# Value matmuls with v2's high and low parts side by side, whole-chunk evictions of k2, one reciprocal a head

**Profile.** How to read it: one execution, slowest core, us unless ns; L and a number is a source line. 1 busy time by engine, 2 the same in 40 slices (tenths; PEclk the granted TensorE clock), 3 DMA queues, 4 the chain that set the end, 5 groups by cost and what they waited for, 6 DMA issues and landing times.

```text
span 345.0 us, 5390 instructions
## 1 busy us (share of the span) xinstructions
PE 324.3 (94%) x1956; PEld 299.8 (87%) x1957; DVE 259.6 (75%) x480; ACT 179.1 (52%) x293; POOL 179.0 (52%) x179
## 2 busy tenths in 40 slices
PE   0798999999999999999999999999999999999982
PEld 0698998788999999999999998999999878889761
DVE  4899999776558576976999286877687764668686
ACT  2832553242434355654333687779789862513610
POOL 5499794776777777300088534464467850110004
PEclk9999999999999999999999999999999999999999
DMA  7767636373453645873333461430335200000004
GB/s 278 278 204 265 238 129 233 110 258 116 148 176 100 229 148 182 280 235 126 123 123 122 112 185 25 108 92 18 105 106 169 94 30 0 1 2 0 2 0 182
DMA packets 18648, 46.01 MB, mean 133 GB/s; under 512 B 4048, under 2 KB 9024, under 8 KB 18624
## 3 DMA queue, kind: packets, MB, share of 16 engines
q1 hardware_dynamic: 14320, 38.56, 34.5%
q10 hardware_dynamic: 2096, 4.72, 4.0%
q0 software_dynamic: 2208, 2.42, 2.4%
HBM read 38.58 MB, written 3.96 MB: 123 GB/s over the span
## 4 chain that ended last, share of the span: by engine, by line
PE 82%; DVE 8%; POOL 4%; ACT 3%; issue 1%; DMA 1%; DVEq 0%; ACTq 0%; POOLq 0%
PE psum L491 23%; PE psum L493 23%; PE psum L492 23%; PE psum L630 5%; POOL w_lo L389 2%; PE psum L595 2%; PE psum L596 2%; PE psum L768 2%; DVE ffn_out L1423 1%; DVE pT_lo L1257 1%; ACT probs L895 1%; PE psum L504 1%; DMA rows<-x_rows 1%; PE psum L572 1%; DVE probs L1117 1%
## 5 line engine op out<-in xcount | busy, mean ns | idle before, releaser
L817 ACT ACTIVATE w_hi<-raw 128x1024 fp32r<-128x1024 f32 x56 | 58.5, 1052 | 16.6 <-PE psum L493 15.6
L491 PE MATMUL psum<-xT_hi,w_hi 128*128 128x384 f32 x192 | 64.9, 338 | 2.0 <-POOL w_lo L389 1.4
L433 POOL DMA_INDIRECT layer<-staged x48 | 55.0, 1146 | 22.1 <-issue 10.9
L493 PE MATMUL psum<-xT_hi,w_lo 128*128 128x384 f32 x192 | 64.5, 336 | 0.0
L492 PE MATMUL psum<-xT_lo,w_hi 128*128 128x384 f32 x192 | 64.5, 336 | 0.0
L389 POOL TENSOR_TENSOR w_lo<-raw,w_hi 128x1024 fp32r<-128x1024 f32 x19 | 48.7, 2574 | 26.0 <-ACT w_hi L817 24.2
L1030 DVE TENSOR_TENSOR w_lo<-raw,w_hi 128x1024 fp32r<-128x1024 f32 x37 | 49.5, 1344 | 8.8 <-ACT w_hi L817 8.5
L459 POOL TENSOR_SCALAR probs<-probs,row_inv 128x384 f32<-128x384 f32 x48 | 27.3, 586 | 38.2 <-DVE row_inv L1126 38.2
L867 ACT ACTIVATE yT_hi<-psum,bias 128x384 fp32r<-128x384 f32 x24 | 14.0, 582 | 58.9 <-PE psum L493 58.9
L491 PE MATMUL psum<-yT_hi,w_hi 128*128 128x384 f32 x128 | 43.2, 337 | 0.0
L493 PE MATMUL psum<-yT_hi,w_lo 128*128 128x384 f32 x128 | 43.0, 336 | 0.0
(11 more groups left out here) (175 smaller groups left out, 695.1 us busy)
## 6 DMA issues: line engine op xcount, KB each, us to landing
raw<-weights SPq DMA_DIRECT2D x56, 512.0 KB, 3.4
ffn_raw<-w_gate_up ACTq DMA_DIRECT2D x6, 512.0 KB, 4.6
layer<-picked SPq DMA_DIRECT2D x3, 576.0 KB, 7.2
rows<-x_rows SPq DMA_DIRECT2D x3, 512.0 KB, 4.1
k_hi<-k_hi SPq DMA_DIRECT2D x16, 96.0 KB, 3.1
k_lo<-k_lo SPq DMA_DIRECT2D x16, 96.0 KB, 3.2
ffn_raw<-w_down ACTq DMA_DIRECT2D x4, 352.0 KB, 5.5
out_rows<-rows SPq DMA_DIRECT2D x5, 256.0 KB, 2.0
```

The costliest lines, as they stand in the source:

```text
L433: pool.indirect_dma_start(layers[g], bass.IndirectOffsetOnAxis(ap=staged[b][:, 0, g:g + 1], axis=0), staged[b][:, 1, g:g + 1], None).then_ ...
L491: pe.matmul(out_ap, a_hi, b_hi, start=first, stop=False)
L493: return pe.matmul(out_ap, a_lo, b_hi, start=False, stop=last)
L817: act.activation(w_hi[:, r, :], raw[r][:], ACT.Copy).then_inc(hi_split, 1)
```

**Starting point.**

| | before |
|---|---|
| time, median of 3 runs | 346.21 us (346.03 to 347.14) |
| time of the profiled execution | 347.02 us, span 345.0 us |
| PE busy | 324.3 us (94% of the span) |
| DVE busy | 259.6 us (75%) |
| ACT busy | 179.1 us (52%) |
| POOL busy | 179.0 us (52%) |
| chain that ended last | PE 82%, DVE 8%, POOL 4%, ACT 3% |
| 203 to 289 us (attention slots), busy | PE 85.1, DVE 61.5, ACT 68.3, POOL 49.0 of 86 us |

**Reference program.**

```python
q = x @ wq.T + bq;  k = x @ wk.T + bk;  v = x @ wv.T + bv        # x: layernormed rows
q2 = (q @ wiq.T + biq).reshape(N, H, D).transpose(1, 0, 2)
k2 = (k @ wik.T + bik).reshape(N, H, D).transpose(1, 0, 2)
v2 = (v @ wiv.T + biv).reshape(N, H, D).transpose(1, 0, 2)
scores = jnp.einsum('hnd,hmd->hnm', q2, k2) * scale + mask[None]
attn = jax.nn.softmax(scores, axis=-1)
out = jnp.einsum('hnm,hmd->hnd', attn, v2)
x = x + out.transpose(1, 0, 2).reshape(N, F) @ wo.T + bo
# then x = x + ffn(layernorm(x)), with quantised activations and weights
```

**Patch.** The low and high parts of v2 of one head lie side by side as the 128 stationary columns, so that one matmul with the high part of the probabilities and one with the low part do for a head's values: the head's own 64 rows of the bank get the products of v2's high part, the other 64 those of its low part. VectorE adds the two halves in the output tail, with one instruction more and a wait on its own step. A chunk of k2 (two heads) is evicted in one instruction of 128 partitions on ScalarE and one on VectorE, into a staging tile `chunk`, of which there is one; SyncE then copies it with four DMAs of both parts into both halves of the tiles that the scores read. The next chunk's eviction waits until these DMAs have landed. VectorE takes one reciprocal of a head's three sums, and GpSimd's normalising waits for it. The tile of v2 has its parts in the order high, low, low, high for a pair of heads, so its evictions write with a stride.

```diff
-            k2_hi = [[sb(f"k2_hi{b}{e}", [P, N], F32R, attention) for e in range(2)] for b in range(2)]
-            k2_lo = [[sb(f"k2_lo{b}{e}", [P, N], F32R, attention) for e in range(2)] for b in range(2)]
+            chunk = sb("chunk", [P, 2, N], F32R, attention)
+            k2 = [[sb(f"k2_{b}{e}", [P, 2, N], F32R, attention) for e in range(2)] for b in range(2)]
...
-        v2_hi = sb("v2_hi", [P, NT, F], F32R)
-        v2_lo = sb("v2_lo", [P, NT, F], F32R)
+        v2 = sb("v2", [P, NT, KT, 4, D], F32R)
...
+        def by_head(ap):
+            return ap.rearrange("p (c e d) -> p c e d", e=2, d=D)
...
             def double_k2(c):
-                b = c % 2
-                for e in range(2):
-                    own, other = HALVES[e], HALVES[1 - e]
-                    sp.wait_ge(k2_hi_ready, 2 * c + e + 1)
-                    sp.dma_start(k2_hi[b][e][other, :].bitcast(F32), k2_hi[b][e][own, :].bitcast(F32)) \
-                        .then_inc(k2_doubled[b][e], 16)
-                    sp.wait_ge(k2_ready, 2 * c + e + 1)
-                    sp.dma_start(k2_lo[b][e][other, :].bitcast(F32), k2_lo[b][e][own, :].bitcast(F32)) \
-                        .then_inc(k2_doubled[b][e], 16)
+                sp.wait_ge(k2_ready, c + 1)
+                for e, own in enumerate(HALVES):
+                    for of in HALVES:
+                        sp.dma_start(k2[c % 2][e][of, :, :].bitcast(F32), chunk[own, :, :].bitcast(F32)) \
+                            .then_inc(k2_doubled[c % 2][e], 16)
...
             def normalise(h):
+                pool.wait_ge(inv_ready, h + 1)
                 for m in range(NT):
-                    pool.wait_ge(inv_ready, NT * h + m + 1)
...
-                    pe.matmul(bank[m][:, 0:N], q2[e][:, c, n], k2_hi[b][e][:], start=True, stop=False)
-                    pe.matmul(bank[m][:, 0:N], q2[e][:, c, n], k2_lo[b][e][:], start=False, stop=True) \
+                    pe.matmul(bank[m][:, 0:N], q2[e][:, c, n], k2[b][e][:, 0, :], start=True, stop=False)
+                    pe.matmul(bank[m][:, 0:N], q2[e][:, c, n], k2[b][e][:, 1, :], start=False, stop=True) \
                         .then_inc(scores_done, 1)
...
             def values(h):
-                first = h // 2 * 2 * D
-                width = D * (1 + h % 2)
+                e = h % 2
                 if h:
                     pe.wait_ge(o_ready, h)
                 pe.wait_ge(pT_ready, h + 1)
                 for c in range(NT):
-                    mm = three(bank[VALUES_BANK][0:width, 0:N], v2_hi[:, c, first:first + width],
-                               v2_lo[:, c, first:first + width], pT_hi[h % 2][:, c, :], pT_lo[h % 2][:, c, :],
-                               c == 0, c == NT - 1)
+                    both = v2[:, c, h // 2, 2 * e:2 * e + 2, :].rearrange("p q d -> p (q d)")
+                    pe.matmul(bank[VALUES_BANK][:, 0:N], both, pT_hi[e][:, c, :], start=c == 0, stop=False)
+                    mm = pe.matmul(bank[VALUES_BANK][:, 0:N], both, pT_lo[e][:, c, :], start=False, stop=c == NT - 1)
                 mm.then_inc(values_done, 1)
...
             def k2_head(c):
                 act.wait_ge(unit_done, unit(K2, c) + 1)
-                for e, of in enumerate(HALVES):
-                    act.activation(k2_hi[c % 2][e][of, :], bank[k2_bank(c)][of, 0:N], ACT.Identity,
-                                   bias=bias[of, BIAS[K2], c:c + 1]).then_inc(k2_hi_ready, 1)
+                if c:
+                    for e in range(2):
+                        act.wait_ge(k2_doubled[(c - 1) % 2][e], 32 * ((c - 1) // 2 + 1))
+                act.activation(chunk[:, 0, :], bank[k2_bank(c)][:, 0:N], ACT.Identity, bias=bias[:, BIAS[K2], c:c + 1]) \
+                    .then_inc(k2_hi_ready, 1)
...
-                        act.activation(v2_hi[:, m, h * HALF:(h + 1) * HALF], bank[V2_BANKS[h][m]], ACT.Copy) \
+                        act.activation(v2[:, m, RING * h:RING * (h + 1), 0:4:3, :], by_head(bank[V2_BANKS[h][m]]), ACT.Copy) \
                             .then_inc(v2_hi_ready, 1)
...
             def inverse_sums(h):
-                b = h % 2
-                for m in range(NT):
-                    dve.wait_ge(exp_ready, NT * h + m + 1)
-                    dve.reciprocal(row_inv[:, b, m:m + 1], row_sum[:, b, m:m + 1]).then_inc(inv_ready, 1)
+                dve.wait_ge(exp_ready, NT * (h + 1))
+                dve.reciprocal(row_inv[:, h % 2, :], row_sum[:, h % 2, :]).then_inc(inv_ready, 1)
...
             def k2_tail(c):
-                for e, of in enumerate(HALVES):
-                    hi, lo = k2_hi[c % 2][e], k2_lo[c % 2][e]
-                    dve.wait_ge(k2_hi_ready, 2 * c + e + 1)
-                    dve.scalar_tensor_tensor(out=lo[of, :], in0=bank[k2_bank(c)][of, 0:N], scalar=bias[of, BIAS[K2], c:c + 1],
-                                             in1=f32(hi[of, :]), op0=ALU.add, op1=ALU.subtract).then_inc(k2_ready, 1)
+                dve.wait_ge(k2_hi_ready, c + 1)
+                dve.scalar_tensor_tensor(out=chunk[:, 1, :], in0=bank[k2_bank(c)][:, 0:N], scalar=bias[:, BIAS[K2], c:c + 1],
+                                         in1=f32(chunk[:, 0, :]), op0=ALU.add, op1=ALU.subtract).then_inc(k2_ready, 1)
...
             def output_tail(h):
-                a = HALVES[h % 2]
+                a, other = HALVES[h % 2], HALVES[1 - h % 2]
+                rest = picked[1][a, h % 2, :]
                 dve.wait_ge(o_hi_ready, h + 1)
-                dve.scalar_tensor_tensor(out=o_lo[a, h // 2, :], in0=bank[VALUES_BANK][a, 0:N],
-                                         scalar=bias[a, BIAS[V2], h // 2:h // 2 + 1], in1=f32(o_hi[a, h // 2, :]),
-                                         op0=ALU.add, op1=ALU.subtract).then_inc(o_ready, 1)
+                step(dve.scalar_tensor_tensor(out=rest, in0=bank[VALUES_BANK][a, 0:N],
+                                              scalar=bias[a, BIAS[V2], h // 2:h // 2 + 1], in1=f32(o_hi[a, h // 2, :]),
+                                              op0=ALU.add, op1=ALU.subtract))
+                dve.tensor_tensor(o_lo[a, h // 2, :], bank[VALUES_BANK][other, 0:N], rest, ALU.add).then_inc(o_ready, 1)
```

More of the change, by code:

```diff
@@ L551, in k2_unit @@
                     elif c > 1:
-                        pe.wait_ge(k2_ready, 2 * c if c > 2 else 2)
+                        pe.wait_ge(k2_ready, c if c > 2 else 1)
                 for k in range(half * KT // 2, (half + 1) * KT // 2):
@@ L667, in first_rows @@
                 if k == 0:
-                    pe.wait_ge(k2_ready, 2 * KT)
+                    pe.wait_ge(k2_ready, KT)
                 pe.wait_ge(o_ready, 2 * k + 2)
@@ L1200, in _ @@
                     for m in range(NT):
-                        s = slice(h * HALF, (h + 1) * HALF)
+                        pairs = slice(RING * h, RING * (h + 1))
                         dve.wait_ge(v2_hi_ready, NT * h + m + 1)
-                        dve.tensor_tensor(v2_lo[:, m, s], bank[V2_BANKS[h][m]], f32(v2_hi[:, m, s]), ALU.subtract) \
-                            .then_inc(v2_ready, 1)
+                        dve.tensor_tensor(v2[:, m, pairs, 1:3, :], by_head(bank[V2_BANKS[h][m]]),
+                                          f32(v2[:, m, pairs, 0:4:3, :]), ALU.subtract).then_inc(v2_ready, 1)
                 if i == 1:
```

**Forecast.** The prediction took TensorE to bound the attention, busy 85.1 of 86 us there. Its terms, -8.2 + 1.7 + 2.5 + 0.6 = -3.4 us, gave 342.8 us, between 340.4 and 346.0.

**Effect.** Slower: a run takes 0.72% more time than it did.

| | before | after |
|---|---|---|
| time, median (range) | 346.22 us (346.03 to 347.14, 5 runs) | 348.76 us (348.37 to 349.38, 5 runs) |
| ratio to before | | 1.0072, 95% interval 1.0056 to 1.0088 |
| span of the profiled execution | 345.0 us | 347.4 us |
| PE busy | 324.3 us | 319.2 us |
| DVE, ACT busy | 259.6, 179.1 us | 261.2, 174.1 us |

The kernel became slower by 2.5 us, where 3.4 us less was forecast. TensorE has the 48 matmuls less, but its work in the attention no longer fits without gaps.

The account below looks back on a forecast made before the run.

Parts of the forecast that it names:

- what goes away: In the attention, three of nine value matmuls from each of 16 heads leave TensorE: 48 x 0.17 = 8.2 us.
- the start, put at 2.5 us: At the attention's start, first scores wait for the whole k2 chunk and its copies, with later work queued behind: 2.5 us lost.
- the way to the other side: First three chunks' doubled DMAs land late, ScalarE's queue stands, longer output tail delays low parts: 347.5 us; slower 0.12.
- how much of the gain comes through: In the attention's slots, not all of the 8.2 us arrives: 1.7 us and 0.6 us are taken off.
- the last slots: Transposes already wait there for the previous head's low part; three or four slots keep their length: about 1.7 us lost.
- VectorE and ScalarE that come close to the shorter slots: In the attention's slots, both engines' work nearly fills the shortened slot: 0.6 us lost.
- the reciprocals: In each head, VectorE gives back two small reciprocals; counted within the 0.6 us term, no size of their own.

**Why the prediction was wrong.**

**The main cause.** The change took 48 matmuls, 8.2 us of TensorE's time, out of a stage in which TensorE was busy 99% of the time, and the kernel became 2.5 us slower, for two reasons. The first is the staging of k2, above all its single tile: eviction, four copies and their landing make a closed chain, of which the next turn starts only when the last copy has landed. Its first two turns took 6.8 and 8.4 us and held the start of the attention, and the second head's transposes came 3.9 us late. With this staging alone put into the kernel before, it took 351.2 us instead of 346.4 (350.2 on average in the two of four executions that had the higher mean clock). The second is that only 1.5 us of the 8.2 came through after that (3.9 us late at the second head, 2.4 us late at the end): most slots, as soon as the missing matmuls made them shorter, were ended by chains over the other engines. With the whole change but the staging, the kernel took 347.6 us: the packed values gave nothing by themselves.

**Right: what goes away.** The value matmuls start 0.17 us apart, and six for a head instead of nine took 0.52 us out of a slot wherever nothing else ended it: in the middle of the attention, every second distance from one head's transposes to the next head's fell from 5.67 to 5.15 us.

**Wrong: the start, put at 2.5 us.** The prediction followed the first two chunks: the first scores late by some 1.6 us (measured 1.0, from 197.76 to 198.80), the second chunk not before about 200 us (measured 200.5). It left the third chunk out of the sum. Its eviction stood until 208.9 us for the second chunk's copies, of which the one waited for took 5.2 us from issue to landing, where that of the first chunk took 3.6; the DMA engines were busy 97% of the time from 203 to 207 us. ScalarE's queue stood with it, and TensorE waited 2.1 us for the chunk. The forecast named that only as the way to the other side. Measured: 3.9 us. With a second staging tile the kernel took 346.3 us, 2.5 us less than the changed one, and the second head came at 210.1 us instead of 212.9; the other 1.0 us of the delay stayed. The Trainium skill, page "Trainium Kernel Development and Optimization", section "Best Practices", advises double buffers so that DMAs and computing overlap; here the second buffer was worth these 2.5 us.

**Wrong: how much of the gain comes through.** This is the step that turned the sign. The prediction took off 1.7 us for the last slots and 0.6 us for VectorE and ScalarE that come close to the shorter slots, 2.3 us in all, so 5.9 us were to arrive; 1.5 us did, and 6.7 us were lost. By their sums both engines had room (VectorE busy 64.2, ScalarE 66.1 of 86 us in the attention); what did not fit were chains of fixed length:

- Every second slot up to head 9 waited for GpSimd's low part of weights, a chain that the prediction does not have. Before, GpSimd was done 0.70 us ahead of TensorE; two shortened slots lie between the start of that chain and its end, and by an estimate from six matmuls of 0.17 us take 1.04 us away. With GpSimd taking this low part before it normalises a head instead of after, these slots became 5.15 us like the others and the kernel took 347.3 us, 1.4 us less.
- In the last slots, the chain through ScalarE and VectorE was said to stay as long as it was, so that three or four of them keep their length. The last two distances did (4.43 and 3.8 us). The three from the eleventh to the fourteenth head became 1.6 us longer, because the change lengthened the chain: the output tail's second instruction on VectorE, 0.55 us and 0.1 us around it, lies in a closed chain of mask, exponentials, high part of the weights, output head and output tail. A turn of it took 4.5 and 4.75 us before and 5.19 us after. Without that instruction (and so without the products of v2's low part) the three slots took 2.1 us less and the kernel 347.0 us.

**Small, as forecast:** the reciprocals. With three a head put back, the changed kernel took 348.9 us, no different.

**What stays open:** the two parts do not add. Alone, the staging cost 4.8 us (3.7 between the traces, where the clock did not fall) and the rest of the change 1.2 us; together they cost 2.5. The traces fit with whole evictions of k2 (0.62 us on VectorE instead of 1.27) that shorten the rings in which the packed values run: from the second to the eleventh head the changed kernel is 1.5 us faster than the one with the old evictions, and from there to the fourteenth head 0.8 us. The single tile's waits are not the cause: with a second staging tile these two stretches are as long as in the changed kernel (48.7 and 15.8 us). No run took the whole evictions apart from the four larger copies that go with them.

**What to carry to other kernels.**

Before a matmul is taken out of a slot that TensorE fills, follow each chain that crosses the slot (who must have finished what, how long after which milestone) and subtract its slack, the time by which it is early: here the slack of one was 0.7 us over two slots, where 1.04 us were taken away. And where a slot runs at a chain's length already, look for instructions that the change adds to that chain: here 0.65 us a turn. Busy sums show neither. And when halves that were handled one by one become one staged whole, count the staging buffer's full turn, landing of the last copy included, against the distance at which the next piece is ready. Here the turns were 6.8 and 8.4 us, where the first three chunks of the kernel before were evicted 4.2 and 6.3 us apart.

**What the runs showed of the hardware.**

TensorE's clock fell in the middle of the attention, behind a stall. From 207 to 210 us TensorE was busy for 1.2 of 3.0 us in the changed kernel, with one gap of 2.1 us. This is the windows view of the changed kernel with GpSimd's low part of weights ahead of its normalising, which has the same stall (columns: window, length, busy us and instructions of PE, PE's loads, DVE, ACT, POOL, then granted clock, DMA share, GB/s):

```profile
207.00:210.00 3.00, 1.20 (x8) 0.87 (x6) 0.49 (x1) 1.11 (x2) 1.21 (x3) 1.00 0.35 132
210.00:213.00 3.00, 2.73 (x9) 2.76 (x10) 2.90 (x9) 2.40 (x7) 0.00 (x1) 0.59 0.58 119
213.00:218.00 5.00, 5.00 (x31) 4.92 (x31) 2.48 (x7) 2.83 (x8) 1.70 (x3) 0.90 0.32 86
```

The granted clock is 0.59 on average from 210 to 213 us, where the changed kernel's profile has 1.00. Matmuls of 384 columns start 0.32 us apart there instead of 0.17, which is the lower of the clock's two levels, and the second head's transposes come 1.1 us later. The Trainium skill, page "TensorE: Matmul & The Clock Gate", section "What's actually happening", has two levels, 1.2 and 2.4 GHz, between which the engine's recent activity decides; the distances in this trace agree with the two levels. It happened in some executions only: three of the ten of this kernel took 348.9 to 349.0 us at a mean clock of 0.990, the others 346.9 to 347.5 us. The profile of the changed kernel with three reciprocals a head shows the same fall (0.65 from 210 to 213 us; 350.4 us, where its other executions took 348.7 to 349.1). With k2's staging alone put into the kernel before, two of four executions, and with the changed kernel's output tail cut to one instruction, four of ten, were longer by 1 to 2 us at a lower mean clock (0.991 or 0.992); none of these was profiled, so the same fall is not shown for them.
